# The order of calls on TensorE, ScalarE and VectorE, written out from the last state-space turns to the seventh feed-forward cycle

## What was changed

The loops of turns 10 to 15 and of cycles 0 to 6 are replaced by single calls in a written-out order on TensorE (from turn 15), ScalarE (from turn 10) and VectorE (from turn 15). From cycle 7 on the three loops are as before. No call is added or left out. `dve_select` gets one more wait: gates of tile q start only when the sum of tile q - 2 is finished. `act_cycle` and `dve_gates` lose their special cases for the early cycles. The diff is cut on ScalarE from cycle 1 and on VectorE from cycle 2; what is left out goes on in the same manner.

```diff
@@ -596,7 +596,7 @@
                 pe_bu(t, g, n, block_bank(g, n))
         for n in range(KC):
             pe_own_bu(t, 0, n)
-        for i in range(NT):
+        for i in range(15):
...
@@ -613,30 +613,88 @@
             if i >= 4:
                 pe_sims(t, i - 4)
 
-        pe_g(t, 0, 0)
-        pe_tr(t, NT - 3)
-        pe_sims(t, NT - 4)
-        pe_g(t, 0, 1)
-        pe_tr(t, NT - 2)
-        pe_sims(t, NT - 3)
-        pe_g(t, 0, 2)
-        pe_tr(t, NT - 1)
-        pe_sims(t, NT - 2)
+        pe_y_half(t, 15, 0)
+        pe_y_half(t, 15, 1)
+        pe_tr(t, 12)
+        pe_sims(t, 11)
+        pe_up(t, 0, 0)
+        pe_tr(t, 13)
+        pe_sims(t, 12)
+        for tt in range(0, 3):
+            pe_g(t, 0, tt)
+        pe_tr(t, 14)
+        pe_sims(t, 13)
+        pe_tr(t, 15)
+        pe_sims(t, 14)
         pe_g(t, 0, 3)
-        pe_up(t, 0, 0)
-        pe_sims(t, NT - 1)
-        for i in range(1, 8):
+        pe_sims(t, 15)
+        pe_up(t, 0, 1)
+        pe_g(t, 1, 0)
+        for i in range(2, 5):
             pe_up(t, 0, i)
-        pe_g(t, 1, 0)
         pe_g(t, 1, 1)
-        for tt in range(4):
-            if tt < 2:
-                pe_g(t, 1, 2 + tt)
-            pe_out(t, 0, 2 * tt)
-            pe_out(t, 0, 2 * tt + 1)
-        for i in range(8):
+        pe_g(t, 1, 2)
+        pe_up(t, 0, 5)
+        pe_g(t, 1, 3)
+        pe_up(t, 0, 6)
+        pe_up(t, 0, 7)
+        for k in range(0, 6):
+            pe_out(t, 0, k)
+        pe_g(t, 2, 0)
+        pe_out(t, 0, 6)
+        pe_out(t, 0, 7)
+        pe_g(t, 2, 1)
+        for i in range(0, 8):
             pe_up(t, 1, i)
-        for n in range(2, NCY):
+        pe_g(t, 2, 2)
+        pe_g(t, 2, 3)
+        for k in range(0, 8):
+            pe_out(t, 1, k)
+        pe_g(t, 3, 0)
+        for i in range(0, 8):
+            pe_up(t, 2, i)
+        pe_g(t, 3, 1)
+        pe_out(t, 2, 0)
+        pe_g(t, 3, 2)
+        pe_out(t, 2, 1)
+        pe_out(t, 2, 2)
+        pe_g(t, 3, 3)
+        for k in range(3, 8):
+            pe_out(t, 2, k)
+        for i in range(0, 8):
+            pe_up(t, 3, i)
+        pe_g(t, 4, 0)
+        pe_g(t, 4, 1)
+        pe_out(t, 3, 0)
+        pe_g(t, 4, 2)
+        pe_out(t, 3, 1)
+        pe_g(t, 4, 3)
+        for k in range(2, 8):
+            pe_out(t, 3, k)
+        for i in range(0, 3):
+            pe_up(t, 4, i)
+        for tt in range(0, 3):
+            pe_g(t, 5, tt)
+        for i in range(3, 8):
+            pe_up(t, 4, i)
+        pe_g(t, 5, 3)
+        for k in range(0, 8):
+            pe_out(t, 4, k)
+        for i in range(0, 8):
+            pe_up(t, 5, i)
+        pe_g(t, 6, 0)
+        pe_out(t, 5, 0)
+        pe_g(t, 6, 1)
+        for k in range(1, 6):
+            pe_out(t, 5, k)
+        pe_g(t, 6, 2)
+        pe_out(t, 5, 6)
...
@@ -744,7 +802,7 @@
         sc.activation(spa[:], a_fm[:], AF.Exp).then_inc(s_softplus, 1)
         sc.wait_ge(s_softplus, 2)
         sc.activation(spa[:], spa[:], AF.Ln).then_inc(s_softplus, 1)
...
@@ -758,61 +816,160 @@
                 act_norm(sc, i - 2)
             if i >= 1:
                 act_stat(sc, i - 1)
+
+        act_exp(sc, 5)
+        act_trev(sc, 7)
+        act_gelu(sc, 10)
+        act_norm(sc, 8)
+        act_stat(sc, 9)
+        act_exp(sc, 6)
+        act_gelu(sc, 11)
+        act_norm(sc, 9)
+        act_stat(sc, 10)
+        act_trev(sc, 8)
+        act_exp(sc, 7)
+        act_gelu(sc, 12)
+        act_norm(sc, 10)
+        act_stat(sc, 11)
+        act_trev(sc, 9)
+        act_exp(sc, 8)
+        act_gelu(sc, 13)
+        act_trev(sc, 10)
+        act_norm(sc, 11)
+        act_stat(sc, 12)
+        act_exp(sc, 9)
+        act_gelu(sc, 14)
+        act_trev(sc, 11)
+        act_norm(sc, 12)
+        act_stat(sc, 13)
+        act_exp(sc, 10)
+        act_gelu(sc, 15)
+        act_trev(sc, 12)
+        act_norm(sc, 13)
+        act_stat(sc, 14)
+        act_exp(sc, 11)
         act_gev(sc, 0, 0)
-        act_exp(sc, NT - 5)
-        act_norm(sc, NT - 2)
-        act_trev(sc, NT - 3)
+        act_norm(sc, 14)
+        act_stat(sc, 15)
         act_gev(sc, 0, 1)
-        act_stat(sc, NT - 1)
-        act_exp(sc, NT - 4)
-        act_trev(sc, NT - 2)
+        act_trev(sc, 13)
+        act_exp(sc, 12)
         act_gev(sc, 0, 2)
-        act_norm(sc, NT - 1)
-        act_exp(sc, NT - 3)
+        act_trev(sc, 14)
+        act_norm(sc, 15)
+        act_trev(sc, 15)
+        act_exp(sc, 13)
         act_gev(sc, 0, 3)
-        act_trev(sc, NT - 1)
-
         sc.wait_ge(s_sims, NT)
+        act_x1(sc, 0)
+        act_x1(sc, 1)
         act_h(sc, 0, 0)
-        act_exp(sc, NT - 2)
-        act_h(sc, 0, 1)
+        act_exp(sc, 14)
+        act_gev(sc, 1, 0)
+        for i in range(1, 5):
+            act_h(sc, 0, i)
         act_silu(sc, 0)
-        for i in range(2, 6):
+        act_gev(sc, 1, 1)
+        act_gev(sc, 1, 2)
+        act_exp(sc, 15)
+        act_silu(sc, 1)
+        for i in range(5, 8):
             act_h(sc, 0, i)
-        act_exp(sc, NT - 1)
-        act_h(sc, 0, 6)
-        act_h(sc, 0, 7)
-        act_x1(sc, 0)
-        act_gev(sc, 1, 0)
-        act_gev(sc, 1, 1)
-        act_silu(sc, 1)
-        act_x1(sc, 1)
-        act_gev(sc, 1, 2)
         act_silu(sc, 2)
+        act_silu(sc, 3)
+        act_gev(sc, 1, 3)
+        act_gev(sc, 2, 0)
         act_x1(sc, 2)
-        act_gev(sc, 1, 3)
-        act_silu(sc, 3)
         act_x1(sc, 3)
         act_silu(sc, 4)
-        for i in range(8):
+        act_x1(sc, 4)
+        act_x1(sc, 5)
+        act_h(sc, 1, 0)
+        act_h(sc, 1, 1)
+        act_silu(sc, 5)
+        for i in range(2, 5):
             act_h(sc, 1, i)
-            if i % 2 == 1:
-                act_x1(sc, 4 + i // 2)
-        act_silu(sc, 5)
-        act_gev(sc, 2, 0)
         act_gev(sc, 2, 1)
+        for i in range(5, 8):
+            act_h(sc, 1, i)
         act_gev(sc, 2, 2)
+        act_gev(sc, 2, 3)
         act_silu(sc, 6)
-        act_gev(sc, 2, 3)
         act_silu(sc, 7)
+        for i in range(6, 10):
+            act_x1(sc, i)
...
@@ -824,14 +981,8 @@
         q = 4 * n
         done = 4 * ((n - 1) % NCH)
         last = n - 1 >= (NR - 1) * NCH
-        act_gev(sc, n, 0)
-        if n == 3:
-            act_silu(sc, q - 2)
-        act_gev(sc, n, 1)
-        act_gev(sc, n, 2)
-        act_gev(sc, n, 3)
-        if n == 3:
-            act_silu(sc, q - 1)
+        for tt in range(4):
+            act_gev(sc, n, tt)
         act_silu(sc, q)
...
@@ -957,6 +1100,8 @@
         q = 4 * n + tt
         i0 = (n // NCH) * 16
         v.wait_ge(s_xy[q % 3], 16 * (q // 3 + 1))
+        if q >= 2:
+            v.wait_ge(s_stok, q - 1)
         x2 = xy[q % 3][:, i0 * 8:(i0 + 16) * 8].rearrange("p (i h b) -> p i h b", h=HEADS, b=2)
         th = xy[q % 3][:, 768:1024].rearrange("p (h a b) -> p h a b", h=HEADS, b=2)
         m5 = mw[q % 2].rearrange("p (i h a b) -> p i h a b", h=HEADS, a=32, b=2)
...
@@ -1063,63 +1208,232 @@
             if i >= 4:
                 dve_c1(v, i - 4)
 
-        dve_norm(v, NT - 1)
-        dve_c2(v, NT - 5)
-        dve_c1(v, NT - 4)
+        dve_norm(v, 14)
+        dve_c2(v, 10)
+        dve_c1(v, 11)
+        dve_norm(v, 15)
+        dve_c2(v, 11)
+        dve_c1(v, 12)
         dve_select(v, 0, 0)
+        dve_c2(v, 12)
         dve_first(v, 0, 0)
-        dve_c2(v, NT - 4)
-        dve_c1(v, NT - 3)
+        dve_c1(v, 13)
         dve_second(v, 0, 0)
+        dve_c2(v, 13)
+        dve_c1(v, 14)
         dve_arg(v, 0, 0)
-        dve_c2(v, NT - 3)
-        dve_c1(v, NT - 2)
         dve_select(v, 0, 1)
+        dve_c2(v, 14)
         dve_first(v, 0, 1)
-        dve_c2(v, NT - 2)
-        dve_c1(v, NT - 1)
+        dve_c1(v, 15)
+        dve_second(v, 0, 1)
         dve_sum(v, 0)
-        dve_second(v, 0, 1)
         dve_arg(v, 0, 1)
-        dve_c2(v, NT - 1)
-        dve_gates(v, 0, 2, 0, (0, 1))
-        dve_gates(v, 0, 3, 0, (2, 3))
-        dve_gates(v, 1, 0, 0, (4, 5))
-        dve_gates(v, 1, 1, 0, (6, 7))
-        dve_gates(v, 1, 2, None, ())
-        dve_gates(v, 1, 3, 1, (0, 1))
-        dve_gates(v, 2, 0, 1, (2, 3, 4, 5))
-        dve_gates(v, 2, 1, 1, (6, 7))
-        dve_gates(v, 2, 2, None, ())
-        dve_gates(v, 2, 3, None, ())
-        for n in range(3, NCY):
-            first = 0 if n == 3 else 1
+        dve_select(v, 0, 2)
+        dve_first(v, 0, 2)
+        dve_c2(v, 15)
+        dve_second(v, 0, 2)
+        dve_sum(v, 1)
+        dve_arg(v, 0, 2)
+        dve_select(v, 0, 3)
+        dve_acc(v, 0, 0)
+        dve_first(v, 0, 3)
+        dve_acc(v, 0, 1)
+        dve_second(v, 0, 3)
+        dve_sum(v, 2)
+        dve_arg(v, 0, 3)
+        dve_select(v, 1, 0)
+        dve_acc(v, 0, 2)
+        dve_acc(v, 0, 3)
+        dve_first(v, 1, 0)
+        dve_sum(v, 3)
+        dve_second(v, 1, 0)
+        dve_arg(v, 1, 0)
+        dve_acc(v, 0, 4)
+        dve_select(v, 1, 1)
+        dve_first(v, 1, 1)
+        dve_second(v, 1, 1)
+        dve_sum(v, 4)
```

(276 more changed lines are left out.)

## What the kernel has to compute

```python
def attn(u):                                  # state-space layer
    a = -softplus(A_diag)
    bu = u @ Bmat.T
    xs = scan(lambda x, b: a * x + b, h0, bu) # over the 4096 tokens
    act = gelu(xs @ Cmat.T + u @ Dmat.T)      # erf gelu
    return nan_to_num(layernorm(act) * gamma + beta)

def ffn(h):
    q = h @ W_q.T                             # 4 heads, 2 x 64 features
    sx, sy = top8(q_x . keys), top8(q_y . keys)
    scores, idx = top8(sx[:, None] + sy[None, :])  # of 64 x 64 = 4096 experts
    w = silu((h . down_embed[idx]) * softmax(scores))
    experts = sum(w * up_embed[idx])
    return silu(h @ W_up.T) @ W_down + experts

x = ln(x + attn(x))
x = ln(x + ffn(x))
```

## The kernel as it stood

| | |
|---|---|
| median of 3 runs | 1221.99 us (1221.36 to 1223.44) |
| the profiled execution, its time | 1221.46 us |
| its span (slowest core) | 1219.6 us |
| PE busy | 1162.6 us (95%) |
| DVE busy | 998.1 us (82%) |
| ACT busy | 589.9 us (48%) |
| POOL busy | 235.5 us (19%) |

### Profiler output for the unedited kernel

The page is one execution under the profiler, slowest core; times in us unless marked ns, Lnnn a source line. Parts: engine busy times, 40 slices in busy tenths (PEclk is TensorE's granted clock), DMA queues, the critical chain, the costliest instruction groups (busy, mean ns, idle before and its releaser), DMA issues.

```text
span 1219.6 us, 16268 instructions; the slowest of 8 cores (1214.2 to 1219.6 us)
## 1 busy us (share of the span) xinstructions
PE 1162.6 (95%) x5440; PEld 524.5 (43%) x5440; DVE 998.1 (82%) x1033; ACT 589.9 (48%) x632; POOL 235.5 (19%) x348
## 2 busy tenths in 40 slices
PE   4999999997888999799999999999999999999997
PEld 1444444443333444344444444444444444444443
DVE  2775688989897999979798797979797887979774
ACT  0003577796745373634353624344343535667571
POOL 5002423364000001111000101200001110637350
PEclk9999999998998999999999999999999999999999
DMA  9998322287721218369431357862126587133123
GB/s 152 174 186 149 88 74 100 70 206 177 154 75 29 78 44 143 59 123 163 83 87 27 80 102 138 117 136 70 41 78 104 105 135 149 52 96 95 44 87 112
DMA packets 117728, 127.58 MB, mean 105 GB/s; under 512 B 73104, under 2 KB 73232, under 8 KB 116496
## 3 DMA queue, kind: packets, MB, share of 16 engines
q0 software_dynamic: 23472, 54.18, 26.5%
q1 hardware_dynamic: 94032, 71.86, 23.7%
q10 hardware_dynamic: 144, 0.52, 0.2%
HBM read 141.90 MB, written 16.78 MB: 130 GB/s over the span
## 4 chain that ended last, share of the span: by engine, by line
PE 84%; DVE 6%; issue 4%; DMA 2%; ACT 2%; POOL 1%; DVEq 0%; ACTq 0%; POOLq 0%; SPq 0%
PE ps L548 17%; PE ps L564 17%; PE ps L587 16%; PE ps L583 16%; PE ps L462 7%; PE ps L491 3%; PE ps L484 3%; PE ps L430 2%; DMA arena<-bmt 1%; PE ps L532 1%; DVE arena L987 1%; DVE arena L979 1%; DMA arena<-u_tok 1%; ACT arena L717 1%; DVE arena L963 1%
## 5 line engine op out<-in xcount | busy, mean ns | idle before, releaser
L717 ACT ACTIVATE arena<-arena 128x4096 bf16<-128x4096 bf16 x64 | 231.3, 3614 | 266.4 <-DVE arena L987 266.4
L587 PE MATMUL ps<-arena 128*128 128x512 bf16 x1024 | 243.6, 381 | 4.5 <-DMA arena<-arena 4.5
L583 PE MATMUL ps<-arena 128*128 128x512 bf16 x1024 | 242.5, 380 | 0.9 <-ACT arena L721 0.9
L548 PE MATMUL ps<-arena 128*128 128x512 bf16 x1024 | 230.9, 384 | 8.7 <-ACT arena L713 8.4
L564 PE MATMUL ps<-arena 128*128 128x512 bf16 x1024 | 226.9, 382 | 9.3 <-ACT arena L721 9.3
L1014 DVE TENSOR_TENSOR arena<-arena,ps 128x512 f32<-128x512 f32 x128 | 87.4, 683 | 91.3 <-PE ps L587 91.1
L548 PEld LDWEIGHTS ps<-arena 128*128 128x128 bf16 x1024 | 100.4, 99 | 136.9 <-issue 22.8
L564 PEld LDWEIGHTS ps<-arena 128*128 128x128 bf16 x1024 | 100.5, 98 | 132.5 <-issue 13.6
L587 PEld LDWEIGHTS ps<-arena 128*128 128x128 bf16 x1024 | 100.5, 98 | 126.4 <-issue 6.6
L583 PEld LDWEIGHTS ps<-arena 128*128 128x128 bf16 x1024 | 100.4, 98 | 122.8 <-issue 2.8
L972 DVE TENSOR_TENSOR arena<-arena 128x4096 bf16<-128x4096 bf16 x64 | 146.5, 2288 | 4.6 <-DVE arena L963 0.9
(11 more groups left out here) (95 smaller groups left out, 891.0 us busy)
## 6 DMA issues: line engine op xcount, KB each, us to landing
arena<-x1t_h SPq DMA_DIRECT2D x16, 1024.0 KB, 6.8
arena<-xy_h SPq DMA_DIRECT2D x64, 256.0 KB, 2.8
arena<-det POOLq DMA_DIRECT2D x32, 256.0 KB, 12.7
arena<-u_tok SPq DMA_DIRECT2D x16, 512.0 KB, 3.9
arena<-wupt POOLq DMA_DIRECT2D x32, 256.0 KB, 13.2
arena<-wdnt POOLq DMA_DIRECT2D x32, 256.0 KB, 9.8
arena<-uem POOLq DMA_DIRECT2D x32, 256.0 KB, 14.5
out<-arena POOLq DMA_DIRECT2D x10, 512.0 KB, 3.0
```

The lines of the kernel that those rows point to most:

```text
L548: m = t.matmul(ps[h][:], x1T[n % 2][:, tt * D + kc * 128: tt * D + (kc + 1) * 128], half(wg, h)[:, kc * 512:(kc + 1) * 512], start=(kc == ...
L583: t.matmul(bank[:], hs[:, ic * CH + tt * 128: ic * CH + (tt + 1) * 128], half(wd, h)[:, ic * 512:(ic + 1) * 512], start=(ic == 0), stop=False)
L587: m = t.matmul(bank[:], sT[(4 * n + tt) % 6][:, ec * 128:(ec + 1) * 128], half(we, h)[:, ec * 512:(ec + 1) * 512], start=False, stop=(ec = ...
L717: sc.activation(mw[q % 2], mw[q % 2], AF.Silu, scale=1.0 / XS).then_inc(s_silu, 1)
```

## Expected

TensorE was taken to bound the kernel over most of its span; of about 42 us (30.6 idle, 12 slow matmuls) 17 stay and 25 go, giving 1197 us, between 1187 and 1212 us.

## On the chip

Change in run time: -2.3%.

The kernel after takes 1193.36 us (median of 4 runs) against 1221.75 us before: 28.4 us less, ratio 0.9767 with a 95% interval of 0.9752 to 0.9781. The profiled execution took 1193.68 us, with a span of 1191.8 us on its slowest core.

A forecast was written before the change was run, and what follows sets the result against it.

The forecast's parts named there:

- The mechanism: From 250 to 550 us TensorE mostly waits for ScalarE, whose `up` Silus and `g` copies queue behind Silus of unfinished gates.
- the two large terms: TensorE, 250 to 550 us: 30.6 us of idle time, and about 12 us of slow matmuls behind about seven pauses.
- The ceiling: From 250 to 550 us on TensorE, about 42 us could be won at most; 17 stay and 25 go.
- 13 us of pauses: TensorE idle time expected to stay: 8 us at the `out` of tile 3 and 5 us in the last turns.
- 4 us of slow matmuls: TensorE's slow matmuls behind the pauses that stay: 4 us expected to remain.
- 8 us of idle time at the `out` of tile 3: TensorE there at about 350 us; VectorE's sum ends at about 355 us, its transpose some 3 us later.
- the forecast's 5 us: TensorE idle time expected to stay in the last turns: 5 us.
- 9 us less waiting of VectorE up to tile 3: Ahead of tile 3's sum, VectorE loses 5.7 us of waiting for a gate Silu, perhaps 3 us more in the last turns.
- The rival: Late gate Silus or the `dve_select` wait hold ScalarE in several cycles, TensorE pauses as often: about 1228 us; slower 0.07.

## Afterwards

### Why the prediction was right, and where its steps missed

The forecast was 1197 us (1187 to 1212), from 25 us less idle time and slow matmuls of TensorE. The kernel took 1193.36 us, 28.4 us less. The mechanism and the two large terms were right; which pauses stay was wrong place by place, and these misses cancelled by luck.

**The main cause.** In the stretch from turn 15 to cycle 6, VectorE is the busiest engine beside TensorE, and its gates, the Silus of ScalarE and the outputs of TensorE hang on one another through lists that are worked through strictly in order. The new lists ask for each result about when it comes: VectorE's waits for Silus fell from 16.7 to 3.9 us and for outputs from 29.6 to 14.1 us (core 1, 250 to 720 us), its gates ran ahead (the `arg` of tile 15 began at 496.8 us instead of 507.0, that of tile 23 at 596.6 instead of 618.2), and TensorE's pauses fell from eleven, 31.7 us, to seven, 14.8 us. VectorE's list and the other two do that only together. With VectorE's list alone put back to the old order, all else new, the kernel took 1220.9 us, the time of before; with VectorE's new list alone on the old kernel it took 1233.8 us, 12 us more than before. Of VectorE's order the slots of the sums are worth some 17 us (about 1210 us with them put back) and those of the adds to `acc` some 10 us (1203.6 us). TensorE's pauses go with these times: in the mean of the eight cores they are 31.6 us before and 12.5 us after, 30.3 us with VectorE's list put back, 26.3 us with the sums and 20.7 us with the adds put back, and 41.8 us with VectorE's new list alone.

**The ceiling.** The forecast took 30.6 us of idle time and some 12 us of slow matmuls behind pauses, 42 us that could be won, and left 17: 13 us of pauses and 4 us of slow matmuls. This was sound. Over all eight cores the stretch of equal work fell by 27.9 us on average (456.2 to 428.4 us), of which 19.1 us are pauses (31.6 to 12.5 us). What TensorE lost by matmuls at the lower clock, an estimate from its busy time in the spans of halved granted clock, fell from 11.7 to 3.8 us. Core 1, the slowest, won less: 22.7 us, of which 16.8 us are pauses.

**What stays, by place.** Here the steps missed, and it is luck that their misses cancelled. The forecast put 8 us of idle time at the `out` of tile 3, with TensorE there at 350 us and the transposed gates at 358 us. No core's TensorE waited there. The forecast's times are of core 2, so they are best counted from its `sims` of turn 11 (268.6 us; 264.4 us on core 1 after): TensorE was expected at tile 3 after 81 us and came after 97.7 us, and the sum of tile 3 was expected to end after 86 us and ended after 94.6 us. So the sum was 8 us late, but TensorE 16 us late. It had 14.8 us of pauses up to there where the forecast allowed 5 us, and the new list puts one more `g` (3.5 us) ahead of that `out`; the remaining 3 us are of the size of its slow matmuls. Of the 14.8 us, the last turns have 6.7 us, near the forecast's 5 us (before they had 10.0 us, the largest of them 5.08 us in front of transposes where the first `up` now waits 4.49 us for the Gelu of turn 15). The other 8.1 us are four pauses in cycles 0 to 2, for which the forecast had no term. The largest is the first `g` of cycle 1, which stands 3.94 us for the load of its tokens, as it is asked for earlier; on core 2 no wait for that load is longer than 0.6 us, and TensorE waits 1.8 us there for the Silu of an `up` result instead.

**Who holds whom.** The forecast named ScalarE, with results of TensorE behind the Silu of late gates, for most pauses. That is what the trace of before shows, for instance a Silu of an `up` result at 501.73 us behind a gate Silu that waited 3.36 us for its gates, and TensorE standing 4.25 us for it. But the engine that a wait names need not be where the cure lies: ScalarE's and TensorE's new lists with the old VectorE list gained nothing. The Trainium skill, "PSUM — Partial Sum Buffer", section "Engine vs sequencer instructions", has the queues of ScalarE and VectorE as strictly first in, first out. The traces agree: in the kernel with VectorE's new list alone, three finished `up` results stood until 564.63 us behind a Silu that waited 7.18 us for its gates. The forecast saw VectorE as what sets the rest that can't go, and counted on 9 us less waiting of VectorE up to tile 3; over the whole stretch its two kinds of waits fell from 46.3 to 18.0 us.

**The rival.** The other side of the forecast was 1228 us, by late Silus and the wait added to `dve_select`. That wait shows no cost: no wait of the `select` line is in core 1's trace of the kernel after. The rest of the rival does exist, but for lists that don't fit one another: 1233.8 us for one new list beside two old ones.

**What stays open.** The new lists in cycle 0 alone won 5.0 us, from cycle 1 on alone 20.1 us; that leaves 3.3 of the 28.4 us, little more than the intervals of the three times allow (nearly 3 us together), so it is open whether anything comes only with both. ScalarE's and TensorE's new lists were not tried apart from each other. In cycle 0 they can't be, as read from the lists: beside the old ScalarE list, the new TensorE list asks for the copy of the first `g` of cycle 1 before it does the last `up` of cycle 0, while ScalarE has that copy behind that `up`; the other way round the circle closes in the same manner. From cycle 1 on it stays untested.

### What to carry to other kernels

Where engines work through fixed lists and hang on one another, the lists are best taken as one object: a new order for one engine alone can cost more than it wins, here 12 us, and its slots must be judged with the partners' lists. Look in such a stretch for the wait of the feeding engine first (here VectorE in front of sums), and give each result one or two more pieces of independent work between the call that makes it and the call that needs it. A reordering gives at most the idle time of the bounding engine in its stretch and the slow matmuls behind it, and here two fifths of the pauses were still there afterwards (12.5 of 31.6 us in the mean of the cores).

### What the runs showed of the hardware

A pause can cost TensorE more than it lasts, as the granted clock fell with the longer ones. Windows of the kernel before, core 1, around the pauses at 502 and 514 us (busy time of PE, PEld, DVE, ACT and POOL, then the granted clock, the DMA share and GB/s):

```profile
500.00:504.00 4.00, 1.55 (x5) 0.63 (x6) 3.79 (x4) 4.00 (x5) 0.00 (x0) 0.83 0.06 24
504.00:508.00 4.00, 4.00 (x15) 1.60 (x14) 3.90 (x3) 2.13 (x3) 1.59 (x4) 0.74 0.45 73
...
512.00:516.00 4.00, 2.42 (x6) 0.89 (x7) 3.90 (x4) 1.93 (x3) 0.00 (x0) 0.61 1.13 217
516.00:520.00 4.00, 4.00 (x19) 1.82 (x18) 3.90 (x2) 1.19 (x2) 0.00 (x0) 0.96 0.83 153
```

Behind the pause at 502 us a fully busy stretch of 4 us does 15 matmuls at a mean granted clock of 0.74, a mix of the levels of 2.4 and 1.2 GHz; the kernel after, with no pause there, has 1.00 from 500 to 520 us and 48 matmuls in each 10 us. The Trainium skill, "TensorE: Matmul & The Clock Gate", section "What's actually happening", says that a clock gate lets pulses through according to how busy the engine has been; these windows agree. Not every pause had that price: around pauses of 1.88 and 2.10 us before (at 311 and 315 us) and of 1.38 us after (at 321 us) the same core's granted clock stayed at 1.00. The mean clock of the whole execution rose from between 0.985 and 0.988 to between 0.992 and 0.995 over the cores, while TensorE's busy time on the slowest core fell by 7.4 us for the same matmuls.
